# Transformer layer on one core: both attention output projections from fp32r parts to fp16 parts, with scales taken from the data

## What was changed

The operands of both output projections become fp16 parts: `ot` and the new weight buffers `owt`, one for each of the four pairs, so that no weight buffer is used twice. Since fp16 has a narrow range of exponents, both operands are multiplied by powers of two, and the sums are multiplied back as VectorE adds them (`y_down`). The powers come from bounds on the data: for cross-attention ScalarE squares and sums the rows of the context and of the value weights (`row_squares`, once, in round 1) and all rows of Wout and w_fc, which are loaded a second time for it through six buffers (`scan_square`, rounds 1 to 6); for self-attention VectorE takes the largest value of `vT`. TensorE spreads each bound over the partitions with a small matmul (`bound_sums`), and VectorE makes the powers with shifts and adds. The blocks of the second projection's weight are loaded into a buffer of their own (`wnat2`) and split in the self rounds (`natural_out_high`, `split_out`), with a multiplication more on GpSimd. The cross rounds of ScalarE and VectorE are written out where they were a hardware loop.

```diff
@@ -151,7 +151,8 @@
-        ot = [at("ot_hi", OT, [P, NB, T], F32R), at("ot_lo", OT + 32768, [P, NB, T], F32R)]
+        ot = [at("ot_hi", OT, [P, NB, T], F16), at("ot_lo", OT + 16384, [P, NB, T], F16)]
+        owt = [at(f"owt{pair}", OT + 32768 + 8192 * pair, [P, 2, 2, KD, P], F16) for pair in range(4)]
@@ -161,6 +162,20 @@
         ctxnat = at("ctxnat", OT + 16384, [P, BP, C], F32)
+        SCANS = 6
+        wvnat = at("wvnat", OT + 24576, [P, NB, C], F32)
+        wnat2 = at("wnat2", SCR + 16384, [P, KD, P], F32)
+        scan = [at(f"scan{u}", OT + 40960 + 4096 * u, [P, D], F32) for u in range(SCANS)]
+        scanned = at("scanned", CONST + 3776, [P, 2 * NB], F32)
+        largest = at("largest", CONST + 3840, [P, 2], F32)
+        each = at("each", CONST + 3872, [P, 2 * NB], F32)
+        expo2 = at("expo2", CONST + 3936, [P, 2], I32)
+        field = at("field", CONST + 3968, [P, 2], I32)
+        powers = at("powers", CONST + 4000, [P, 8], F32)
+        sums = at("sums", CONST + 4032, [P, 2], F32)
+        power_of = at("power_of", CONST + 4064, [P, 2], I32)
+        o_up, ow_up, y_down, downs = [powers[:, 2 * i:2 * i + 2] for i in range(4)]
...
@@ -351,27 +373,32 @@
-            def split_out(t):
-                split_low(out_weights(t), wnat, t + 5 * NB + 2)
-            for b in range(2, NB + 2):
-                split_low(wt[b % 2], wnat, b + (4 * NB + 2))
-                if b > 2:
-                    scale_ternary(b - 3, (b + 1) % 2)
+            def split_out(b):
+                hi, lo = out_weights(b)
+                pool.wait_ge(ow_hi, b + 1)
+                nc.gpsimd.tensor_scalar(wnat2[:, :, :], wnat2[:, :, :], ow_up[:, 1:2], None,
+                                        ALU.mult).then_inc(out_scaled, 1)
+                pool.wait_ge(out_scaled, b + 1)
+                nc.gpsimd.tensor_tensor(lo, wnat2[:, :, :], hi, ALU.subtract).then_inc(ow_split, 1)
+            split_low(wt[0], wnat, 4 * NB + 4)
+            for t in range(1, NB):
+                if t < NB - 2:
+                    split_low(wt[t % 2], wnat, t + (4 * NB + 4))
+                split_out(t - 1)
+                scale_ternary(t - 1, (t - 1) % 2)
             pool.wait_ge(bias_wide_in, 16)
-            split_out(2)
+            split_out(NB - 1)
             add_bias(0)
-            split_out(3)
             add_bias(1)
+            scale_ternary(NB - 1, 1)
             add_bias(2)
-            for b in range(4, NB):
-                scale_ternary(NB + b - 5, (b + 1) % 2)
-                split_out(b)
-                if b == 5:
-                    add_bias(3)
-            scale_ternary(READY - 3, 1)
-            scale_ternary(READY - 2, 0)
-            pool.wait_ge(w_split, 2 * NB + 1)
+            scale_ternary(NB, 0)
+            scale_ternary(NB + 1, 1)
+            add_bias(3)
+            for c in range(NB + 2, READY - 1):
+                scale_ternary(c, c % 2)
+            pool.wait_ge(ow_split, NB)
             normalise(2, xd)
@@ -399,6 +426,14 @@
+            def bound_sums(width, n):
+                pe.wait_ge(bounds_ready, n)
+                b, k = banks.next()
+                wait_if(pe, tr_free[b], k - 1)
+                nc.tensor.matmul(tr[b][:, 0:width], ones[:, 0:1].to_broadcast([P, P]), largest[:, 0:width],
+                                 start=True, stop=True).then_inc(tr_full[b], 1)
@@ -582,8 +617,11 @@
             cross_round(1, 1, False)
+            bound_sums(2, 1)
             for t in range(2, NB):
                 cross_round(t, t % 2, True)
+                if t == NB - 2:
+                    bound_sums(2, 2)
@@ -597,7 +635,7 @@
                             last = nc.tensor.matmul(part, ot[op][:, k, i * P:(i + 1) * P],
-                                                    wpair[pair % 2][:, :, wp, k, :],
+                                                    owt[pair][:, :, wp, k, :],
                                                     start=(k == 0 and op == wp and i % 2 == 0),
...
@@ -823,12 +863,21 @@
-            with sp.Fori(1, NB) as t:
+            load_w(wvnat[:, :, :], wkv[NB * P:2 * NB * P, :].rearrange("(t p) c -> p t c", p=P), wv_in)
+            def load_scan(i):
+                wait_if(sp, scan_done, i - SCANS + 1)
+                load_w(scan[i % SCANS][:, :], rows_of(wout if i < NB else wfc, i % NB), scan_in[i % SCANS])
+            for t in range(1, NB):
                 sp.wait_ge(w_hi, t * 2)
...
                 load_w(kvnat[:, 1, :], rows_of(wkv, t + NB), kvnat_in)
+                for i in scans_in(t):
+                    load_scan(i)
             def load_wout(t):
@@ -893,34 +942,38 @@
                 sp.wait_ge(w_split, t + 1)
-                load_w(wnat[:, :, :], cols_of(wqkv, t) if t < NB else cols_of(wfc, t - NB), wnat_in)
+                load_w(wnat[:, :, :], cols_of(wqkv, t), wnat_in)
+            def load_out_block(b):
+                wait_if(sp, ow_split, b)
+                load_w(wnat2[:, :, :], cols_of(wfc, b), ow_in)
+            sp.wait_ge(x_spilled, 16)
+            load_out_block(0)
             for c in range(2):
...
                 load_w_block(t)
+                if t > 3:
+                    load_out_block(t - 3)
                 load_wf(t)
...
                     keep_ternary(t - 4)
-            load_w_block(NB)
+            load_out_block(NB - 3)
             load_wf(NB)
             keep_ternary(NB - 4)
-            load_w_block(NB + 1)
-            load_w_block(NB + 2)
+            load_out_block(NB - 2)
             keep_ternary(NB - 3)
+            load_out_block(NB - 1)
...
                 back(xd, spill, j)
-                if j == 0:
-                    load_w_block(NB + 3)
             load_wf(NB + 1)
-            load_w_block(NB + 4)
             load_wf(NB + 2)
...
                 keep_ternary(NB - 2 + j)
-                load_w_block(NB + 5 + j)
                 load_wf(NB + 3 + j)
...
@@ -1045,7 +1098,22 @@
                     nc.scalar.activation(out_part(0, t, two), sc[two][:, :].rearrange("p (b q) -> p b q", b=BP),
-                                         ACT.Copy).then_inc(o_hi, 1)
+                                         ACT.Copy, scale=o_up[:, p:p + 1]).then_inc(o_hi, 1)
+            def out_weight_high(b):
+                for g in range(2):
+                    round_high(out_weights(b)[0][:, 4 * g:4 * g + 4, :], (4, P), w_hi, scale=ow_up[:, 0:1])
+            def scan_square(i):
+                act.wait_ge(scan_in[i % SCANS], 16 * (i // SCANS + 1))
+                part = scan[i % SCANS][:, :]
+                nc.scalar.activation(part, part, ACT.Square, accum_out=scanned[:, i:i + 1]).then_inc(scan_done, 1)
+            def row_squares(src, first):
+                for j in range(NB):
+                    part = src[:, j, :]
+                    nc.scalar.activation(part, part, ACT.Square,
+                                         accum_out=each[:, first + j:first + j + 1]).then_inc(rows_done, 1)
@@ -1076,18 +1144,31 @@
                 if attend:
+                    if t == 2:
+                        act.wait_ge(scaled, 1)
                     out_high(0, t - 2)
-                weight_high(1 - u, 0)
-                weight_high(1 - u, 1)
+                else:
+                    row_squares(ctxnat, 0)
+                    act.wait_ge(wv_in, 16)
+                    row_squares(wvnat, NB)
+                if t < NB - 1:
+                    weight_high(1 - u, 0)
+                    weight_high(1 - u, 1)
+                else:
+                    act.wait_ge(scaled, 2)
+                    out_weight_high(0)
                 take_projection(u, qT, q_ready)
+                for i in scans_in(t):
+                    scan_square(i)
                 take_projection(1 - u, kT, k_ready)
...
                 take_projection(u, vT, v_ready)
+                if t in (1, NB - 2):
+                    banks.skip(1)
             cross_round(1, 1, False)
-            with rounds(act, 1, NB // 2, banks.per(16) + [(proj, 6)]) as r:
-                for u in range(2):
-                    cross_round(r * 2 + u, u, True)
+            for t in range(2, NB):
+                cross_round(t, t % 2, True)
@@ -1095,10 +1176,15 @@
-            def natural_high(u, n, parts=None):
+            def natural_high(u, n):
                 act.wait_ge(wnat_in, n * 16 + 16)
-                nc.scalar.activation((parts or wt[u])[0][:, :, :], wnat[:, :, :], ACT.Copy).then_inc(w_hi, 1)
+                nc.scalar.activation(wt[u][0][:, :, :], wnat[:, :, :], ACT.Copy).then_inc(w_hi, 1)
+            def natural_out_high(b):
+                act.wait_ge(ow_in, 16 * (b + 1))
+                nc.scalar.activation(out_weights(b)[0], wnat2[:, :, :], ACT.Copy, scale=ow_up[:, 1:2]).then_inc(ow_hi, 1)
...
@@ -1196,12 +1270,18 @@
                 if attend:
+                    if t == 2:
+                        act.wait_ge(scaled, 3)
                     out_high(1, t - 2)
                 take_projection(u, qT, q_ready, bq[:, par(t)])
```

(138 more changed lines are left out.)

## The program it belongs to

```python
def cross(q, ctx, Wq, Wkv, Wout):          # 16 heads of 64
    k, v = split(ctx @ Wkv.T)
    out = softmax(causal(q @ Wq.T @ k.T / 8)) @ v
    return out @ Wout.T

def self_attention(x, w_qkv, b_qkv, w_fc, b_fc):
    q, k, v = split(x @ w_qkv + b_qkv)      # 16 query heads, one key and value head of 64
    out = softmax(causal(q @ k.T / 8)) @ v
    return out @ w_fc + b_fc

x = x + cross(layernorm(x), ctx, Wq, Wkv, Wout)
x = x + self_attention(layernorm(x), w_qkv, b_qkv, w_fc, b_fc)
x = x + ffn(layernorm(x), ternary(W_fc), ternary(W_proj))
```

## Where the time went without the edit

| | |
|---|---|
| time, median of 3 runs | 1064.84 us (1063.5 to 1066.25) |
| the profiled execution's own time | 1063.16 us |
| its span in the trace | 1061.4 us |
| busy: TensorE matmuls / VectorE / ScalarE / GpSimd | 1025.9 / 657.1 / 476.6 / 298.2 us |
| share of TensorE in the chain that ended last | 85% |
| share of the output projections' matmuls (L599) in it | 16.3% |
| L599, one weight load (fp32r, 128x128) / one matmul (256 columns) | 192 / 283 to 286 ns |
| L739, one weight load (bf16, 128x128) / one matmul (512 columns) | 98 / 379 ns |
| L599's first and last matmul start at | 213.0 and 566.1 us |

### One profiled run, no edit

The page is one execution under the profiler, slowest core; times in us unless marked ns, Lnnn a source line. Parts: engine busy times, 40 slices in busy tenths (PEclk is TensorE's granted clock), DMA queues, the critical chain, the costliest instruction groups (busy, mean ns, idle before and its releaser), DMA issues.

```text
span 1061.4 us, 18833 instructions
## 1 busy us (share of the span) xinstructions
PE 1025.9 (97%) x7836; PEld 715.1 (67%) x7836; DVE 657.1 (62%) x1063; ACT 476.6 (45%) x808; POOL 298.2 (28%) x153
## 2 busy tenths in 40 slices
PE   5799999999999999999999999999999999999998
PEld 4688888799998877789997444444444555554443
DVE  5535444444334599775966989889977675655501
ACT  3333443420114343441224787777888435353420
POOL 2100000000032222337523465465556222222200
PEclk9899999999999999999999999999999999999999
DMA  7011011025205413235416333323334444655441
GB/s 257 4 58 31 31 31 50 22 80 179 61 1 195 146 58 101 81 106 193 120 61 240 118 116 123 125 94 129 108 111 150 144 134 143 195 166 191 150 138 40
DMA packets 78787, 118.91 MB, mean 112 GB/s; under 512 B 5552, under 2 KB 50608, under 8 KB 78448
## 3 DMA queue, kind: packets, MB, share of 16 engines
q1 hardware_dynamic: 78704, 117.72, 33.9%
HBM read 88.08 MB, written 29.36 MB: 111 GB/s over the span
## 4 chain that ended last, share of the span: by engine, by line
PE 85%; DVE 10%; ACT 2%; issue 1%; DMA 1%; POOL 1%; SPq 0%; DVEq 0%; ACTq 0%; POOLq 0%
PE pj L781 21%; PE pj L739 19%; PE pj L421 18%; PE pj L599 16%; PE tr L399 7%; PE sc L498 1%; PE sc L475 1%; PE sc L408 1%; DVE wb L1435 1%; DVE gsum L1432 1%; DMA ctxnat<-in_ctx 1%; DVE xt_lo L1295 1%; DVE sm L1352 1%; DVE sm L1361 1%; DVE rowmax L1360 1%
## 5 line engine op out<-in xcount | busy, mean ns | idle before, releaser
L781 PE MATMUL pj<-hsplit,ternT 128*128 128x512 f16 x1024 | 225.9, 379 | 0.0
L350 POOL TENSOR_TENSOR wb<-wb,gscale 128x1024 bf16<-128x1024 bf16 x64 | 122.4, 1913 | 244.9 <-DVE wb L1437 244.9
L599 PE MATMUL pj<-wpair,ot_hi 128*128 128x256 f32 x1024 | 188.3, 286 | 1.6 <-DVE xd L1483 1.4
L781 PEld LDWEIGHTS pj<-hsplit,ternT 128*128 128x128 bf16 x1024 | 99.5, 98 | 114.2
L599 PEld LDWEIGHTS pj<-wpair,ot_hi 128*128 128x128 f32 x1024 | 159.2, 192 | 2.7 <-DVE xd L1483 1.6
L421 PE MATMUL pj<-xt_hi,wpair 128*128 128x512 f32 x512 | 156.8, 407 | 1.9 <-DVE xt_lo L1295 1.9
L739 PE MATMUL pj<-xf_lo,ternT 128*128 128x512 f16 x512 | 153.7, 379 | 0.0
L739 PE MATMUL pj<-xf_hi,ternT 128*128 128x512 f16 x512 | 153.6, 379 | 0.0
L599 PE MATMUL pj<-wpair,ot_lo 128*128 128x256 f32 x512 | 144.8, 283 | 0.0
L1123 ACT ACTIVATE turned<-tr,up 128x128 bf16<-128x128 bf16 x256 | 69.4, 382 | 109.6 <-PE tr L399 109.6
L1432 DVE TENSOR_REDUCE gsum<-wb 128x16 f32<-128x1024 bf16 x64 | 77.6, 1213 | 59.4 <-ACT wb L1108 51.6
(11 more groups left out here) (135 smaller groups left out, 1375.0 us busy)
## 6 DMA issues: line engine op xcount, KB each, us to landing
wf<-in_L_ffn_W_fc SPq DMA_DIRECT2D x32, 512.0 KB, 3.7
ternary_kept<-turned SPq DMA_DIRECT2D x64, 256.0 KB, 2.0
ternT<-ternary_kept SPq DMA_DIRECT2D x64, 256.0 KB, 2.8
wf<-in_L_ffn_W_proj SPq DMA_DIRECT2D x32, 512.0 KB, 4.2
xs<-in_x SPq DMA_DIRECT2D x2, 2048.0 KB, 13.6
wnat<-in_L_xattn_Wq SPq DMA_DIRECT2D x8, 512.0 KB, 3.3
wnat<-in_L_xattn_Wout SPq DMA_DIRECT2D x8, 512.0 KB, 3.3
xs<-in_x SPq DMA_DIRECT2D x4, 1024.0 KB, 10.7
```

Source lines behind the costliest of these rows:

```text
L350: nc.gpsimd.tensor_tensor(part, part, gscale[u][:, :].unsqueeze(2).to_broadcast([P, GR, GROUP]), ALU.mult).then_inc(tern_ready, 1)
L599: last = nc.tensor.matmul(part, ot[op][:, k, i * P:(i + 1) * P], wpair[pair % 2][:, :, wp, k, :], start=(k == 0 and op == wp and i % 2 == ...
L781: last = nc.tensor.matmul(pj[s][n][:, :], ternT[q][:, k, :], hsplit[:, blk, part, n * BANK:(n + 1) * BANK], start=(blk == 0 and part == 0) ...
```

## On the chip

About level: a run takes 0.2% less time than it did.

The changed kernel takes 1062.09 us (median of 14 runs, 1060.66 to 1063.65) against 1064.82 us before (14 runs): the ratio is 0.998, with a 95% interval of 0.9971 to 0.9989. It is faster by about 0.2%, where 1.1% was forecast.

A forecast was written before the change was run, and what follows sets the result against it. TensorE was taken to bound the kernel nearly everywhere, VectorE as much in the self rounds. -17.5 + 3 + 1 + 2.5 - 0.5 = -11.5 gave 1053.3 us; predicted 1053.5, range 1045 to 1063.

The forecast's parts named there:

- The gain: Both output projections: 1,536 matmuls at 109 ns instead of 120 remove about 17.5 us, nearly all on the path.
- The rival: Output projections: switching weights every 256 columns sets the 120 ns; nothing gained, added 6 us remain, 1071 us; slower 0.10.
- The cost of the scales in the cross rounds: Cross rounds: ScalarE's squares stall TensorE 3 us in the first; later scans fall into idle time, 1 us allowed.
- The step that failed: Self rounds and second projection: VectorE's added scale work costs 2.5 us; weight parts moved to GpSimd give 0.5 back.
- VectorE's tiny instructions: Self rounds: a dozen of them, with the reduction over the values, add 2.5 us.
- the waits that go: Second projection: some waits behind its weight parts go as these move to the self rounds, 0.5 us back.

The follow-up runs named there:

- The kernel with both moves: Changed kernel with the first bias ahead of the last split and the weight blocks' multiplication moved from GpSimd to ScalarE; 1068.17 us, ratio 1.0036.

## Afterwards

### Why the prediction was wrong

The change made the kernel faster by 2.7 us by the medians (1062.09 against 1064.82 us, ratio 0.998), and 11.5 were forecast, to 1053.5 us with 1045 to 1063 as its range. The time fell inside the range, by less than 1 us and thanks to its width; the sum was wrong.

**The gain was right.** Forecast were 109 ns for an fp16 matmul of 256 columns where fp32r took 120, and 17.5 us in all. Measured were 10.48 us for 96, 109.2 ns, and 17.3 us. The first projection, where nothing else was in the way, became 7.9 us shorter, of 8.6. The Trainium skill, in "TensorE: Matmul & The Clock Gate", section "Back-to-back issue gap", gives columns / 2.4 + 2.5 ns for the gap of an isolated matmul at full clock, an estimate of 109.2 ns for 256 columns, and says that sustained streams come out otherwise (131 ns for 512). This trace's sustained streams take the isolated figure: 109.2 ns for 256 columns, and 216 for 512. The rival, that the 120 ns come from switching weights at every 256 columns whatever the format and stay, is refuted: the weights still switch there, and one fp16 weight load takes 98 ns, as the bf16 load did that the forecast went by, and hides. Whether the 11 ns come from the columns or from the shorter weight load (192 ns in fp32r) was not separated.

**The cost of the scales in the cross rounds was right.** Forecast were 3 us for the first round and 1 for the rest; 2.7 and 0.4 were measured, and with fixed powers instead of the scans and squares 2.9 of the 3.1 went away.

**The step that failed is the one on the self rounds and the second projection.** It read GpSimd's 18 busy microseconds of 68 as room for the weight parts, and gave 2.5 us of loss to VectorE's tiny instructions and 0.5 of gain to the waits that go. Measured in the traces: the self rounds grew by 5.8 us, and the second projection, worth 8.6 us by its matmuls, became only 2.3 us shorter. Together that is 12.1 us worse than the shorter matmuls alone, where 2 were forecast. This is the main cause of the small result: GpSimd's added work, and its place in GpSimd's program, kept VectorE, and TensorE behind it, waiting. Taking three parts of it away gave 4.2, 1.7 and 2.8 us back in their stretches, 8.7 of the 12.1; no run has all three together.

- *GpSimd holds up VectorE in the self rounds: 4.2 of the 5.8 us.* The multiplication and the subtraction of each weight block (2.85 and 2.13 us) run beside VectorE, which sets the pace there (62.7 us busy of 68 before). VectorE instructions with one operand in SBUF or two, tiny ones among them, waited in some places for a whole GpSimd instruction: 1.22 us became 3.30, 0.43 became 2.55. The trace before had shown it already, where 0.43 us became 2.65 beside GpSimd's split of another weight. With GpSimd's two instructions cut to four columns of 1024, and the loads, ScalarE's passes and matmuls left, the self rounds went from 114.7 to 110.5 us, and TensorE's waits for VectorE there from 8.5 to 4.2. (The whole time doesn't show it: the medians are 1060.99 and 1057.11 us on two chips, and the ratio to the kernel before is 0.9955 for both.) The Trainium skill, "SBUF — State Buffer", section "Who interferes with whom", says that VectorE and GpSimd share one pair of ports, as a lock for a whole instruction, and that reductions on this chip don't take it; the trace agrees, since the row maximum (`rowmax`) keeps its 1.22 us in all eight places beside GpSimd. The other 1.6 us were not split further; VectorE's own scale work, left out on another order of GpSimd's work, was worth 3.2.
- *A bias in the wrong place in GpSimd's program.* The bias that the first addition needs stood behind the last split, which waited 14 us for ScalarE. TensorE waited 5.7 us for that addition. With the bias ahead of the split the addition started at 489.1 us and not at 496.5 (2 of these 7.4 us are an earlier start of that execution), but the second projection was only 1.7 us shorter, since the next addition was late too: a VectorE instruction of 0.17 us took 4.43 beside GpSimd's next bias, and TensorE waited 3.7 us.
- *The longer waits cost TensorE's clock as well.* After that wait of 3.7 us the granted clock was 0.50 (1.2 GHz of 2.4) for some 5 us of matmuls, 24 of which took 5.30 us. With unread matmuls in the wait it stayed at 1.00, the 24 took 2.79 us, and the second projection took 95.3 us instead of 98.1. So this wait cost 3.7 us in idle time and 2.8 in slow matmuls. Of the changed kernel's four waits in the self rounds the first, of 3.1 us, was followed by half clock (0.89 over its 15 us), and the three of 1.8 us were not (1.00). The forecast had counted neither idle time nor clock. The total time with and without the unread matmuls can't be told apart (ratios to before 0.9957 and 0.9955), so the 2.8 us are shown in the stretch alone.

**Where my own repair failed.** Moving the multiplication from GpSimd to ScalarE was expected to give 3 to 6 us and cost 6.7 (1068.84 us). GpSimd's remaining instructions met VectorE's tiny ones (0.17 us became 2.12), TensorE's longest wait grew from 3.1 to 4.4 us, and the clock fell twice in the self rounds to 0.77 over 15 us, where the changed kernel had 0.89 and 1.00. That GpSimd holds up VectorE is shown by cutting its work; that less GpSimd time always helps is refuted. What part ScalarE's added pass has in the 6.7 us stays open.

Putting six of the eight blocks back into the second projection, with the new number format and the scales kept, gave 1058.30 us, 0.47% under the kernel before, against 0.2% for the change. But that order also puts the first bias ahead of the last split, which with the blocks left in the self rounds gave 0.45%: whether the move into the self rounds cost more than it gave is not shown. What stays open: how the 8.6 us would come back in full. No run here has the fp16 parts without either engine in the other's way.

### What to carry to other kernels

Here the faster matmul was worth its nanoseconds where TensorE had no other engine close behind it (7.9 of 8.6 us), and not where it had (2.3 of 8.6). Where VectorE is about as busy as TensorE (62.7 and 64.5 of 68 us), idle time on GpSimd is not free room: look in the trace before for VectorE instructions that grow beside GpSimd's. It is no one-to-one charge either: cutting 14 GpSimd instructions of 35 us to four columns each gave 4.2 us. Look at the order of each engine's program for work that a step needs at once and that stands behind something late. A wait of TensorE of 4 us cost nearly double here, because the matmuls behind it ran at half clock: filling the wait gave 2.8 us back in its stretch, which the whole time doesn't show.

### What was not expected of the hardware

- The tiny instruction can be the one that waits longest: VectorE's 0.17 us on 128x4 integers took 4.43 us beside one bias addition of GpSimd (4.50 us).
- GpSimd's multiplication by one scalar takes 2.85 us on 128x1024 fp32, while its normalisation of the same size, with two operations, takes 1.2 us in the same trace. Why was not tried.
- The kernel with both moves spread from 1063.86 to 1074.52 us over ten runs, the kernel before over 4.8 us in 24 runs. Its order of instructions is fixed; no run here shows why.
